# A dense graph layer on one core: one chunk of nine without u, and lanes' picks by four comparisons

## The diff under test

- Chunk 2 gets no u in PSUM. VectorE takes the maximum of the four slots' v sums with -u (relu(u + v) = u + max(v, -u)), instead of VectorE's copy of u ahead of the chunk. The result goes to `relu[:, NA]`, which GpSimd adds up in place of chunk 3's.
- The four u that are missing go in with the last projection: u is x times a matrix, so 4 times that matrix times W2 is added once to `centre`, by which x is multiplied anyway. `centre` has a row more, for the ones that are kept beside x.
- Chunk 3's relu goes from ScalarE to VectorE's running sum. ScalarE now has chunks 1, 5 and 7. It sets u for chunks 0, 1, 4, 5 and 8 (before: 0, 1, 4, 6, 8); the chunks that keep their buffer's sums are 3 and 6 (before: 3 and 5).
- ScalarE holds -u in place of u, and its order changes: the copy of x precedes the setting of u for chunk 4, and the low part of the next graph's u and v precedes that for chunk 8.
- The lanes' picks are four comparisons with a constant instead of one with two broadcast operands.
- Numbering of slots and assignment of lanes are each issued one chunk earlier, at the end of the graph before.
- At the start, part of the preparation is put between the first chunks.

```diff
...
@@ -45,20 +46,20 @@
     LANES = 7
     BASE = (C - 1) * CS
     GROUP = (0, 1, 2, 3, 4, 5, 6, None, 7)
-    BY_ACT = (1, 3, 5, 7)
-    BY_DVE = (0, 2, 4, 6, 8)
-    SET = (0, 1, 4, 6, 8)
-    PUT = 2
-    KEPT = (3, 5)
+    BY_ACT = (1, 5, 7)
+    BY_DVE = (0, 3, 4, 6, 8)
+    BARE = 2
+    SET = (0, 1, 4, 5, 8)
+    KEPT = (3, 6)
     NA = len(BY_ACT)
     ND = len(BY_DVE)
-    PICK_ORDER = (0, 1, 2, 3, -3, 4, 5, -5, 6, 8)
+    PICK_ORDER = (0, 1, 2, 3, 6, -6, -3, 4, 5, 8)
     PICK_AT = ((1, 5), (1, 7), (2, 1), (2, 3), (2, 5), (2, 7), (3, 1), (3, 3), (3, 7), (4, 3))
...
         w2_top = sb("w2_top", [HH, O], F32)
...
-        centre = sb("centre", [F, F], F32)
+        centre = sb("centre", [F + 1, F], F32)
+        w_ut = sb("w_ut", [HH, 2, F + 1], F32)
...
-            for s in range(CS):
-                nc.gpsimd.memset(slot_ones[:, s:s + 1], float(BASE + 1 + s)).then_inc(pool_const, 1)
+            nc.gpsimd.memset(chunks_b[:], -float(BASE // CS)).then_inc(pool_const, 1)
...
             def add_pairs(b):
-                pool.wait_ge(relu_done, NA * b + 2)
+                pool.wait_ge(relu_done, NA * b + 1)
+                pool.wait_ge(bare_done, b + 1)
                 wait(pool, added, ADDS * b)
                 for part in (slice(0, 2), slice(2, 4)):
-                    nc.gpsimd.tensor_tensor(total[:, part], relu[:, 0, part], relu[:, 1, part], ALU.add).then_inc(added, 1)
+                    nc.gpsimd.tensor_tensor(total[:, part], relu[:, 0, part], relu[:, NA, part], ALU.add).then_inc(added, 1)
 
             def add_third(b):
-                pool.wait_ge(relu_done, NA * b + 3)
+                pool.wait_ge(relu_done, NA * b + 2)
                 pool.wait_ge(added, ADDS * b + 2)
                 for part in (slice(0, 2), slice(2, 4)):
-                    nc.gpsimd.tensor_tensor(total[:, part], total[:, part], relu[:, 2, part], ALU.add).then_inc(added, 1)
+                    nc.gpsimd.tensor_tensor(total[:, part], total[:, part], relu[:, 1, part], ALU.add).then_inc(added, 1)
                 pool.wait_ge(added, ADDS * b + 4)
                 nc.gpsimd.tensor_tensor(half[:], total[:, 0:2], total[:, 2:4], ALU.add).then_inc(added, 1)
 
             def add_lanes(b, q):
-                pool.wait_ge(relu_done, NA * b + 4)
+                pool.wait_ge(relu_done, NA * b + 3)
                 wait(pool, h_t_ready, b - 1)
-                nc.gpsimd.tensor_tensor(half_l[q][:], relu[:, 3, 0:2], relu[:, 3, 2:4], ALU.add).then_inc(added, 1)
...
+                elif c - 3 == BARE:
+                    act.wait_ge(bare_done, b + 1)
+                elif c - 3 in BY_DVE:
+                    act.wait_ge(sum_done, ND * b + BY_DVE.index(c - 3) + 1)
                 else:
                     act.wait_ge(relu_done, NA * b + BY_ACT.index(c - 3) + 1)
-                nc.scalar.activation(D[buffer(c)][:, :, 0:H], u[q][:].unsqueeze(1).to_broadcast([P, CS, H]),
-                                     ACT.Copy).then_inc(u_set, 1)
+                nc.scalar.activation(D[buffer(c)][:, :, 0:H], minus_u[q][:].unsqueeze(1).to_broadcast([P, CS, H]),
+                                     ACT.Copy, scale=-1.0).then_inc(u_set, 1)
...
             def take_relu(b, c):
                 k = BY_ACT.index(c)
                 act.wait_ge(D_ready, C * b + c + 1)
-                wait(act, added, ADDS * (b - 1) + (2, 2, 4, 6)[k])
+                wait(act, added, ADDS * (b - 1) + (2, 4, 6)[k])
                 nc.scalar.activation(relu[:, k], D[buffer(c)][:, :, 0:H], ACT.Relu).then_inc(relu_done, 1)
...
-                wait(act, u_put, b - 1)
-                nc.scalar.activation(u[q][:], pa[:, 0:H], ACT.Copy).then_inc(u_done, 1)
+                wait(act, bare_done, b - 1)
+                nc.scalar.activation(minus_u[q][:], pa[:, 0:H], ACT.Copy, scale=-1.0).then_inc(u_done, 1)
...
+                    if isinstance(b, int) and b == 0:
+                        copy_lane_t(0, 0)
+                        copy_mask_l(0)
                     take_relu(b, 1)
-                    set_u(b, q, 4)
+                    if isinstance(b, int) and b == 0:
+                        copy_w_ut()
                     if more:
                         if gi + 1 == G:
                             act.wait_ge(scale_done, n + 2)
                         copy_x_t(b + 1, p_next, gi_next)
-                    take_relu(b, 3)
-                    set_u(b, q, 6)
+                    set_u(b, q, 4)
+                    set_u(b, q, 5)
                     if more:
                         high_part(b + 1, 1 - q)
                     take_relu(b, 5)
-                    set_u(b, q, 8)
                     if more:
                         low_part(b + 1, 1 - q)
+                    set_u(b, q, 8)
...
-            nc.vector.tensor_scalar(quarter_b[:], ident[:], -1.0 / CS, None, ALU.mult).then_inc(const, 1)
-            nc.vector.tensor_scalar(centre[:], ident[0:F, 0:F], 0.5, -0.5 / F, ALU.mult, ALU.add).then_inc(const, 1)
-            dve.wait_ge(const, 10)
+            nc.vector.tensor_scalar(quarter_b[:], ident[:], 1.0 / CS, None, ALU.mult).then_inc(const, 1)
+            nc.vector.tensor_scalar(centre[0:F], ident[0:F, 0:F], 0.5, -0.5 / F, ALU.mult, ALU.add).then_inc(const, 1)
+            nc.vector.memset(centre[F:F + 1], 0.0).then_inc(const, 1)
...
-            def put_u(b, q):
-
-                dve.wait_ge(u_done, b + 1)
-                wait(dve, sum_done, ND * b)
-                dve.wait_ge(o_acc, OC * b + 1)
-                nc.vector.tensor_copy(D[buffer(PUT)][:, :, 0:H],
-                                      u[q][:].unsqueeze(1).to_broadcast([P, CS, H])).then_inc(u_put, 1)
...
-                nc.vector.tensor_tensor(fewer[p][:], pv[:, 3 * G:4 * G], slots_f[:], ALU.add).then_inc(placed, 1)
+                nc.vector.tensor_tensor(fewer[p][:], pv[:, 3 * G:4 * G], slots_f[:], ALU.subtract).then_inc(placed, 1)
...
             def pick_lanes(n, p):
                 dve.wait_ge(slot_l_done, n + 1)
-                nc.vector.tensor_tensor(pick[p][:, LANES * CS:LANES * CS + CS],
-                                        slot_l[:].unsqueeze(1).to_broadcast([P, CS, G * N]),
-                                        slot_ones[:].unsqueeze(2).to_broadcast([P, CS, G * N]),
-                                        ALU.is_equal).then_inc(lanes_picked, 1)
+                for s in range(CS):
+                    nc.vector.tensor_scalar(pick[p][:, LANES * CS + s], slot_l[:], float(BASE + 1 + s), None,
+                                            ALU.is_equal).then_inc(lanes_picked, 1)
...
+            def bare_chunk(b, q):
+                dve.wait_ge(D_ready, C * b + BARE + 1)
+                dve.wait_ge(u_done, b + 1)
+                wait(dve, added, ADDS * (b - 1) + 2)
+                nc.vector.tensor_tensor(relu[:, NA], D[buffer(BARE)][:, :, 0:H],
+                                        minus_u[q][:].unsqueeze(1).to_broadcast([P, CS, H]),
+                                        ALU.max).then_inc(bare_done, 1)
+
+            def add_u_back():
+
+                dve.wait_ge(u_back_ready, 1)
+                nc.vector.scalar_tensor_tensor(out=centre[:], in0=pv[0:F + 1, 0:F], scalar=float(CS), in1=centre[:],
+                                               op0=ALU.mult, op1=ALU.add).then_inc(centre_done, 1)
...
                             sum_chunk(b, q, c)
+                        if c == BARE:
+                            bare_chunk(b, q)
+                        if isinstance(b, int) and (b, c) == (0, 5):
+                            centre_w2()
+                        if isinstance(b, int) and (b, c) == (1, 3):
+                            add_u_back()
...
-                        if later and (gi, c) == (1, 0):
+                        if later and (gi, c) == (0, 8):
                             number_slots(n + 1, 1 - p)
...
-                        if later and (gi, c) == (2, 0):
+                        if later and (gi, c) == (1, 8):
                             assign_lanes(n + 1, 1 - p)
...
                     beyond(b, q, p, gi)
-                    if among(1, b, B):
-                        put_u(b + 1, 1 - q)
...
-                pe.matmul(pv[:, 0:O], x_t[gi][0:F], centre[:], start=True, stop=False)
+                pe.matmul(pv[:, 0:O], x_t[gi][:], centre[:], start=True, stop=False)
                 pe.matmul(pv[:, 0:O], h_t[0:HH, 0:N], w2_top[:], start=False, stop=False)
...
+            def add_v_alone(d, q, p, gi, first):
+                for k in range(BANKS):
+                    for s in range(PER_BANK):
+                        one_hot = pick[p][:, first + PER_BANK * k + s, gi * N:(gi + 1) * N]
+                        for t in range(2):
+                            last = pe.matmul(d[:, PER_BANK * k + s, 0:H], one_hot, uv[q][:, t, H:2 * H],
+                                             start=s == 0 and t == 0, stop=s == PER_BANK - 1 and t == 1,
+                                             skip_group_check=True)
+                return last
...
```

(91 more changed lines are left out.)

8 lines of the change are left out of this document (1 added, 7 removed).

## What the kernel has to compute

```python
# x (128 graphs, 128 nodes, 64 features), adj (128, 128, 128); W1 (128, 192), W2 (192, 64)
mask = (adj > 0.0).astype(x.dtype)
W1a, W1b = (W1[:F], W1[F:])
xj_proj = x @ W1a
diff = x[:, :, None, :] - x[:, None, :, :]
h = relu(xj_proj[:, :, None, :] + diff @ W1b + b1)      # per pair j, k: relu(u[j] - w[k])
hm = einsum('bjkh,bjk->bjh', h, mask)                    # sum over the neighbours k of j
deg = sum(mask, axis=-1)
gnn = hm @ W2 + deg[..., None] * b2
out = layernorm(x + gnn, axis=-1)
```

## Where the time went without the edit

| | before |
|---|---|
| time, median of 3 | 1614.62 us |
| profiled execution: its own time | 1607.2 us |
| its span | 1605.4 us |
| granted TensorE clock, mean | 0.995 |
| TensorE (PE) busy | 1406.1 us, 88% |
| VectorE (DVE) busy | 1339.3 us, 83% |
| ScalarE (ACT) busy | 1310.7 us, 82% |
| GpSimd (POOL) busy | 1214.7 us, 76% |
| DMA queue with the inputs and outputs | 4.2% of 16 engines |
| chain of work that ended last | PE 28%, ACT 25%, issue 24%, DVE 17%, POOL 3% |

### One profiled run, no edit

The page is one execution under the profiler, slowest core; times in us unless marked ns, Lnnn a source line. Parts: engine busy times, 40 slices in busy tenths (PEclk is TensorE's granted clock), DMA queues, the critical chain, the costliest instruction groups (busy, mean ns, idle before and its releaser), DMA issues.

```text
span 1605.4 us, 43554 instructions
## 1 busy us (share of the span) xinstructions
PE 1406.1 (88%) x13257; PEld 1170.7 (73%) x13257; DVE 1339.3 (83%) x2195; ACT 1310.7 (82%) x2529; POOL 1214.7 (76%) x1233
## 2 busy tenths in 40 slices
PE   4988989988888988888888898888988888898897
PEld 3777777777777777777777777777777777777776
DVE  6888888888888888888888889888888888888884
ACT  3888888888888888888888888888888888888786
POOL 2878788777788677877777887777777778877786
PEclk9999999999999999999999999999999999999998
DMA  1000000000000000000000000000000000000000
GB/s 30 6 15 12 14 14 14 7 11 14 14 13 8 11 13 14 14 15 7 10 14 14 14 7 14 11 13 14 14 7 11 14 14 13 9 14 10 8 5 6
DMA packets 52778, 19.46 MB, mean 12 GB/s; under 512 B 36099, under 2 KB 52612, under 8 KB 52612
## 3 DMA queue, kind: packets, MB, share of 16 engines
q1 hardware_dynamic: 52612, 16.94, 4.2%
HBM read 12.73 MB, written 4.19 MB: 11 GB/s over the span
## 4 chain that ended last, share of the span: by engine, by line
PE 28%; ACT 25%; issue 24%; DVE 17%; POOL 3%; DVEq 1%; ACTq 1%; SPq 0%; POOLq 0%; DMA 0%
PE D L905 15%; ACT relu L406 12%; DVE run L667 7%; ACT D L399 3%; PE pv L889 3%; PE pv L890 2%; ACT uv L423 2%; ACT uv L417 2%; PE pv L891 2%; PE pa L865 1%; DVE lane L633 1%; DVE mask L570 1%; POOL total L339 1%; DVE slot L597 1%; DVE above L579 1%
## 5 line engine op out<-in xcount | busy, mean ns | idle before, releaser
L905 PE MATMUL D<-uv,pick 128*128 128x192 f16 x9216 | 930.8, 247 | 73.0 <-ACT D L399 24.9
L905 PEld LDWEIGHTS D<-uv,pick 128*128 128x128 bf16 x9216 | 769.0, 99 | 191.6 <-issue 87.2
L667 DVE SCALAR_TENSOR_TENSOR run<-D,run 128x768 f32<-128x768 f32 x512 | 486.3, 950 | 113.1 <-PE D L905 112.5
L406 ACT ACTIVATE relu<-D 128x768 f32<-128x768 f32 x512 | 412.6, 806 | 198.0 <-PE D L905 177.3
L399 ACT ACTIVATE D<-u 128x768 f32<-128x768 f32 x640 | 519.8, 812 | 60.7 <-DVE run L667 38.1
L333 POOL TENSOR_TENSOR total<-relu 128x384 f32<-128x384 f32 x256 | 272.8, 1086 | 224.0 <-ACT relu L406 223.7
L339 POOL TENSOR_TENSOR total<-total,relu 128x384 f32<-128x384 f32 x256 | 287.8, 1144 | 55.8 <-ACT relu L406 51.1
L650 DVE TENSOR_SCALAR pick<-slot 128x2048 bf16<-128x2048 bf16 x256 | 218.4, 854 | 0.0
L346 POOL TENSOR_TENSOR half_l<-relu 128x384 f32<-128x384 f32 x128 | 127.7, 998 | 58.5 <-ACT relu L406 58.5
L341 POOL TENSOR_TENSOR half<-total 128x384 f32<-128x384 f32 x128 | 162.2, 1267 | 10.0
L591 DVE COPY D<-u 128x768 f32<-128x768 f32 x128 | 123.0, 961 | 46.1 <-DVEq L713 37.9
(11 more groups left out here) (134 smaller groups left out, 1658.5 us busy)
## 6 DMA issues: line engine op xcount, KB each, us to landing
adj_in<-in_adj_dram SPq DMA_DIRECT2D x32, 256.0 KB, 2.9
x_in<-in_x_dram SPq DMA_DIRECT2D x32, 128.0 KB, 2.2
out_dram<-y SPq DMA_DIRECT2D x128, 32.0 KB, 1.4
w1a<-in_L_gnn_W_dram SPq DMA_DIRECT2D x1, 48.0 KB
w1b<-in_L_gnn_W_dram SPq DMA_DIRECT2D x1, 48.0 KB
w_top<-in_L_gnn_W_dram SPq DMA_DIRECT2D x1, 24.0 KB
w_low<-in_L_gnn_W_dram SPq DMA_DIRECT2D x1, 24.0 KB
w_uv<-in_L_gnn_b_dram SPq DMA_DIRECT2D x1, 0.8 KB
```

Source lines behind the costliest of these rows:

```text
L406: nc.scalar.activation(relu[:, k], D[buffer(c)][:, :, 0:H], ACT.Relu).then_inc(relu_done, 1)
L667: return nc.vector.scalar_tensor_tensor(out=run[q][:], in0=D[buffer(c)][:, :, 0:H], scalar=0.0, in1=with_, op0=ALU.max, op1=op)
L905: last = pe.matmul(d[:, PER_BANK * k + s, 0:H], one_hot, uv[q][:, t, H:2 * H], start=False, stop=not alone and s == PER_BANK - 1 and t == ...
```

## A guess before measuring

The prediction took VectorE to bound one graph of four, and ScalarE with the hand-over of three PSUM buffers the others. It summed 35 + 19 + 4 = 58 us, so 1614.6 - 58 = 1557 us, range 1525 to 1600.

## Timing with the edit

The edit saved 3.1% of the run time.

The changed kernel takes 1564.38 us (median of 4 runs, 1563.46 to 1567.3), the kernel before, run beside it, 1615.32 us: ratio 0.9685, 95% interval 0.9666 to 0.9704, so 51 us or 3.1% less. The profiled execution took 1563.6 us, its span is 1561.8 us, 43.6 us less than before.

What follows compares the result with a forecast made beforehand.

Steps and rivals of the forecast that it cites:

- The copy of u gives way to the maximum: On VectorE, the copy of u (961 ns) is replaced by the maximum with -u, estimated at 0.95 us; nothing gained.
- Fewer relu operations on ScalarE: ScalarE loses one of four relus per graph, 806 ns; a quarter counted in three graphs of four, 0.2 us x 96 = 19 us.
- The two moved operations: Slot numbers and lane owners made a chunk earlier cut part of TensorE's 40 us wait ahead of the back projection; 4 us.
- The four comparisons: VectorE's lanes' picks, 2.35 us, become four of 0.23 us: 1.4 us less in 32 groups, 46 us, 35 on the path.
- The way to be slower: VectorE takes chunks 2, 3, 4 in a row, ScalarE's u for chunk 5 waits; 0.6 us net per graph, about 1635 us; slower 0.11.
- The start: The prediction has no term for the start of the kernel; its sum holds only 35 + 19 + 4 us.

## Looking back

### Why the time came out near the forecast although three of its steps did not hold

The kernel went from 1615.3 to 1564.4 us (ratio 0.9685), forecast were 1557 us with 1525 to 1600. The change has three parts: the regrouping (chunk 2 without u, chunk 3's relu on VectorE, one relu less on ScalarE), the moves (slot numbers and lane owners made a chunk earlier, at the end of the graph before) and the four comparisons. The main cause of the gain is that the moves and the comparisons take work out of the stretch of VectorE that sets the length of most graphs. Together they take 113 us off the regrouped kernel, while the regrouping by itself adds 65 us. With the regrouping alone the kernel took 1677.3 us, 4.0% more than before; with the moves too 1611.0 us, as before; with the comparisons too, but not the moves, 1641.5 us; with all three 1564.4 us. The parts do not add up: in the old grouping the moves and the comparisons took only 24 us off (1612.5 to 1588.6 us).

The traces show why. In the changed kernel the time of a graph goes from VectorE's first running sum through its work up to the sum of chunk 6, then through ScalarE's fixed order behind that sum (u for the next graph's chunk 0, the relu of chunk 7, u for chunk 1, the transposed sums, the empty slots' term), and VectorE waits for the last of these with its next first running sum. It does so behind the first, second and third graph of each group, 92 times in all; behind the fourth it waits for other things or for nothing. The moves and the comparisons take work out of VectorE's part of this path (the two moved operations now stand where VectorE would wait for the empty slots' term), the regrouping puts work into it.

- **The copy of u gives way to the maximum, and nothing is gained there.** The durations were right (961 and 949 ns), the step was wrong, because it counted time and not place. The copy stood behind the last running sum. Now VectorE has three operations between the sums of chunk 0 and chunk 6 (for chunks 2, 3 and 4) where it had two (2 and 4), so 0.95 us more in the stretch that counts. With the regrouping alone the second graph of a group took 13.89 us, before 11.80, and the kernel 65 us more. That is more than the one operation: with only the moves undone, where this graph has the same 13.89 us, three VectorE steps in the stretch are also longer than before with no edit to them, by 1.4, 0.5 and 0.8 us (below, on contention). What ScalarE's changed order, a part of the regrouping, has to do with it was not tried.
- **Fewer relu operations on ScalarE, 19 us, as ScalarE bounds the graphs without the lanes' picks.** Wrong. With that relu cut to 2 of 192 columns in the old kernel, ScalarE was busy for 75 us less, the second and third graphs kept their 11.79 and 11.73 us, and the kernel was 1.2% slower. The bound was read from a busy time of 11.11 in 11.80 us, but that stretch was cut ahead of the graph's first running sum and left a part of the graph out: in the whole graph, from 804.77 to 817.53 us, ScalarE was busy 10.50 of 12.76 us and GpSimd 11.88. What does set the length of these graphs in the kernel before was not tried. That the place counts on ScalarE too is shown in the new kernel: one more operation of this size costs 151 us between the setting of u for the next graph's chunk 0 and the relu of chunk 7, and 14 us ahead of the setting of u for chunk 5.
- **The two moved operations, 4 us.** This term was the most mis-sized. Put back, they cost 77 us. The forecast saw only TensorE's 40 us of waiting for them. Put back in the new grouping they stand between VectorE's first running sum and chunk 6's, 0.68 and 0.74 us, and push what is behind them into GpSimd's way: in the graph looked at, the three subtractions of slot numbers then take 2.12 us instead of 1.49, and the comparison that finds the lanes' owners 1.17 instead of 0.69. VectorE is busy for 48 us more in all. In the old grouping the same moves gave 22 us, and 28 us between two executions near full clock.
- **The four comparisons, 35 us on the path.** The mechanism was right. Put back, the single operation costs 47 us. The four comparisons took 1.40 us per group where 0.92 had been estimated, so against the 2.35 us of the kernel before they save 0.95 us and not 1.4. But the single operation took 2.57 us in the new kernel, and the first graph, which is full of VectorE (11.22 of 11.95 us with the comparisons), grew by 1.2 us and the second by 0.2. So the 35 us is near what was measured partly by luck.
- **The way to be slower** that the forecast named, VectorE with chunks 2, 3 and 4 in a row, is real: 65 us when nothing takes work away. Its price was worked out wrongly: 0.6 us more per graph than is given back would be 77 us above the kernel before in 128 graphs, and the 20 us that were stated come out only if the 77 us are put on top of the forecast. The wait that it named (u for chunk 5, for the maximum) is longer too, 149.5 us with the regrouping alone against 100.9 in the changed kernel, but ScalarE has slack there. The wait that counts is that of u for the next graph's chunk 0.
- **The start** was put at nothing. The first running sum begins 3.2 us earlier than before.

So a sum of 35 + 19 + 4 us met 51 us by luck, as its errors cancel. In pairs: the regrouping costs 65 us alone and is worth 24 us once the moves and the comparisons are there (old grouping with both: 1588.6 us), as its cost falls on a stretch that then has room. Much of this last figure may be the clock's: in the profiled execution of that kernel, 1592.5 us at a mean granted clock of 0.978, the lower clock behind the loop's turns took some 20 us, while the changed kernel ran at 0.994 to 0.996. By this estimate the old grouping with the moves and the comparisons would take about 1572 us at full clock, 8 us more than the changed kernel, 3 of them from the start. Whether the regrouping is what keeps the clock up is not shown.

A part of the gain seems to be given back to contention between VectorE and GpSimd. The second graph of a group in the changed kernel, VectorE from its first running sum on and then GpSimd:

```profile
808.75 0.96 DVE L674 SCALAR_TENSOR_TENSOR run<-D,empty 128x768 f32<-128x768 f32 x1 [0.54 <-ACT empty L438]
809.90 0.96 DVE L691 TENSOR_TENSOR relu<-D,minus_u 128x768 f32<-128x768 f32 x1 [0.19 <-PE D L944]
810.77 0.28 DVE L714 TENSOR_SCALAR z<-pv,scale 128x64 f32<-128x64 f32 x1
810.96 1.49 DVE L611 TENSOR_SCALAR slot<-slot 128x512 bf16<-128x512 bf16 x3
...
815.49 1.50 DVE L657 TENSOR_SCALAR pick<-slot 128x2048 bf16<-128x2048 bf16 x1
```

```profile
811.18 2.13 POOL L337 TENSOR_TENSOR total<-relu 128x384 f32<-128x384 f32 x2
```

and in the kernel before:

```profile
833.49 0.69 DVE L603 TENSOR_SCALAR slot<-slot 128x512 bf16<-128x512 bf16 x3
...
837.42 0.68 DVE L650 TENSOR_SCALAR pick<-slot 128x2048 bf16<-128x2048 bf16 x1
```

```profile
831.99 0.59 POOL L356 TENSOR_TENSOR acc<-half 128x192 f32<-128x192 f32 x1
834.83 1.95 POOL L333 TENSOR_TENSOR total<-relu 128x384 f32<-128x384 f32 x2 [2.25 <-ACT relu L406]
```

The maximum is ready earlier than chunk 3's relu was, so GpSimd begins its pair of additions at 811.18, within the three subtractions of slot numbers, which take 1.49 us. Before, GpSimd was idle in that place from 832.6 to 834.8 us, and the same three took 0.69 us. The comparison that makes picks from the slots takes 1.50 us instead of 0.68: GpSimd's next addition begins at 814.90, ahead of it, and before it began at 837.56, behind it. Both lie on the path, between the first running sum and chunk 6's, and together make 1.6 us; this graph takes 12.20 us and took 11.80.

Over the kernel the subtractions take 25.7 us more, the picks from the slots 22 us (218.4 to 240.6) and the mask 11 us (22.6 to 33.7), while the merging of picks takes 20 us less (104.8 to 85.1). That eats what the comparisons save: VectorE's busy time stays at 1342 us. The Trainium skill, "SBUF — State Buffer", section "Who interferes with whom", states that VectorE's faster two-port mode and GpSimd exclude each other for a whole instruction. The traces agree: one of the three subtractions takes 1.08 us instead of 0.29, with GpSimd's additions of 1.07 us each beside it. What the kernel would take without this contention was not tried.

### What to carry to other kernels

On an engine that works in a fixed order, ask of each operation not how long it is but between which two hand-overs it stands: the same operation, once per graph, cost 151 us on the path between two graphs and 14 us where the engine waited anyway. A high busy share does not show a bound; take the operation away once before counting on it, and cut the stretch in which it is read from one hand-over to the same one of the next round. Measure the parts of a change singly and together, since parts that cost alone can pay in company.

### What the runs showed of the hardware

- The duration of a VectorE operation on 16-bit data in SBUF changed with what GpSimd did in that moment: 274 to 1103 ns for the same subtraction in the changed kernel, 273 to 297 ns in the kernel before. No edit was made to the operation; GpSimd's additions came at another time.
- Kernels that differ by a few operations on other engines drew different TensorE clocks: of the 104 graphs of groups 4 to 29, 42 were below full clock with one more operation in ScalarE's row behind chunk 6, 9 in the old grouping with the moves and the four comparisons, 2 in the kernel before, none in the changed kernel. These are counts of one execution each; four runs of the old grouping with the moves had mean clocks from 0.980 to 0.997.
- In the old grouping with the moves and the comparisons, the clock fell to 1.2 GHz for some 8 us behind a standstill of 2.69 us at the loop's turn, which made that graph 15.42 us long instead of 12.33, and behind another standstill of 3.06 us it did not fall.
- At the turn of the loop TensorE stood for 1.6 us in the mean before the change (21.3 us over 13 waits), 1.4 us in the changed kernel (18.9 over 14), 2.7 us in the old kernel with a shorter relu on ScalarE (37.3 over 14) and 2.6 us in the changed kernel with one more operation in ScalarE's row behind chunk 6 (36.2 over 14).
